# A graph-attention kernel: scores ahead of one-hots, key transposes in mid step, and bucket loads behind long operations

## The chip, the cores and the metric

The kernel runs on one core of a Trainium2 chip, in one launch. The metric is the device time in microseconds (us) of the execution. One core has five instruction streams that run side by side and wait for each other by semaphores: TensorE (PE in the profile; PEld is its weight loads), VectorE (DVE), ScalarE (ACT), GpSimd (POOL) and SyncE (SP, which here only starts DMAs). Each stream is executed in the order in which the program has it.

## What is computed

The program is a small graph network over 6250 nodes and 100,000 edges: graph attention, an expert layer, a graph convolution and a second expert layer. The change lies in the attention alone:

```
h  = (x @ W).reshape(n, 4, 64)               # 4 heads of 64
hl = sum(a_l * h, -1);  hr = sum(a_r * h, -1)
e  = leaky_relu(hl[row] + hr[col], 0.2)
e_max = segment_max(e, row)
ee = exp(e - e_max[row])
att = ee / segment_sum(ee, row)[row]
out = segment_sum(att[:, :, None] * h[col], row)
```

## The kernel before

An earlier stage sorts the edges by destination row into 880 tiles of 128 edges, so that two neighbouring tiles always belong to one block of 128 nodes (a bucket). `attend` takes them in 110 octets of 8 tiles, 4 pairs each. What an octet needs is spread over four steps, and in every step each engine works on several octets at once: `stepped` (L151) takes a list of (lag, body) and calls, in step t, each body for octet t - lag, in the order of the list. That list is the order of an engine's instructions; no scheduler changes it. The loop body is four steps long.

In one step the bodies are:

- GpSimd, `fetch` (octet t): 8 indirect gathers of 128 rows, which wait until ScalarE has weighed the rows that lay in those slots before (`weighed`).
- TensorE: `spread_first` and three more `spread_pair` (octet t-1) spread the keys of a pair over the partitions, 4 matmuls each, into `ps_max`; `look` (t-2) looks up each edge's row value and maximum by 8 small matmuls, which the trace shows as 16 passes; `scatter_first` and three `scatter_pair` (t-3) sum the weighed rows into `ps_sum`; `turn_keys` (t) transposes the keys of the next octet. Before, `turn_keys` is next to last in the list.
- VectorE: four `reduce_pair` (t-1, L992) take the maxima out of `ps_max`; `hots` (t-2, L1024) writes the one-hots for the scatter; `score` (t-2, L1033, L1036 and L1039) makes the scores from what `look` found; `rescale` (t-3, L1049) and four `add` (L1058) bring `ps_sum` into the accumulator; `locate` (t-1, L1019) writes the one-hots for `look`; `follow` (t-1, L998 to L1012) carries the running maximum through six short dependent operations, of which L1008 writes `hlm`, which `look` reads, and the last, L1012, writes `fall`.
- ScalarE: `exponentials` (t-2, L954) waits for `score`; `weigh` (t-2, L961) multiplies 32 row pieces, with `evict` (t, L946, the keys' copy out of PSUM) in between; `falls` (t-1).

The accumulator's address depends on the pair's bucket, a number in memory: `here` (L1042) loads it into a register with `value_load`, once in `rescale` and once in each `add`, five times in a step. An `add` waits for the `add` before it, since both may write the same bucket. `look` waits for a semaphore `chained`, which VectorE raises when it has itself waited for L1008.

Of the kernel before, what the change touches and what calls it, by code (L numbers as in the profile page):

```python
# [5 lines left out]
ALU = mybir.AluOpType  # L6
# [32 lines left out]
HEADS, HD = 4, 64  # L39
# [4 lines left out]
OCTS = ET // OCT  # L44
ODD = OCT // 2
ROWS = 4
# [749 lines left out]
def attend(nc, c):  # L796
# [2 lines left out]
    c.phase = "attend"  # L799
    W = HD + 1  # L800
    sem = lambda name: nc_sem(nc, c, name)
    (copied, passed, turned, evicted, spread, reduced, chain, chained, scaled, located, looked, scoring, scored,
     exped, weighed, oh_made, scattered, added, fallen, rescaled, tables, tabled) = (
        sem(s) for s in ("copied passed turned evicted spread reduced chain chained scaled located looked "
                         "scoring scored exped weighed oh_made scattered added fallen rescaled tables tabled").split())
    emptied = sem("emptied")
    gathered = [sem(f"gathered{k}") for k in range(2 * ROWS)]
# [2 lines left out]
    with ExitStack() as ctx:  # L810
# [55 lines left out]
        @block.tensor  # L866
        def _(pe):
            pe.sem_inc(spread, 2 * ODD)
            pe.sem_inc(scattered, 2 * ODD)
            pe.sem_inc(turned, ROWS)  # L870
            pe.sem_inc(looked, 2)
            for h in range(HEADS):
                last = pe.transpose(ps_sum[0:TILES, h // 2, (h % 2) * P:(h % 2) * P + P],
                                    c.hl[:, :].rearrange("p (t h) -> p t h", h=HEADS)[:, :, h], c.ident[:, :])
            last.then_inc(tables, 1)
            for a in range(2):
                pe.wait_ge(tabled, 2 * a + 1)
                for h in range(HEADS):
                    last = pe.matmul(ps_max[:, h // 2, h % 2, 0:OCTS * 5 // 2], hlt[:, h, :],
                                     c.owner[:, :, :].rearrange("p o j -> p (o j)")[:, a * (OCTS * 5 // 2):(a + 1) * (OCTS * 5 // 2)],  # L880
                                     start=True, stop=True)
                last.then_inc(tables, 1)
            pe.wait_ge(tabled, 5)

            def turn_keys(o, k, turn):
                pe.wait_ge(coded[k], 16 * turn + 16)
                pe.wait_ge(evicted, o + 1)
                for h in range(2):
                    pe.wait_ge(gathered[2 * k + h], DONE * turn + DONE)
                    for m in range(QUAD * h, QUAD * h + QUAD):  # L890
                        last = pe.transpose(ps_key[0:KEYS, m * P:(m + 1) * P],
                                            row[:, OCT * k + m, D + HEADS:RW].bitcast(BF16), c.ident16[:, :])
                last.then_inc(turned, 1)

            def spread_pair(o, k, j):
                pe.wait_ge(reduced, o * ODD + j + 1)
                for h in range(HEADS):
                    last = pe.matmul(ps_max[:, j % 2, h // 2, (h % 2) * 2 * P:(h % 2) * 2 * P + 2 * P],  # L898
                                     c.sel[:, h, :], keys[:, k % 2, j * 2 * P:(j + 1) * 2 * P],
                                     start=True, stop=True)  # L900
                last.then_inc(spread, 1)

            def spread_first(o, k, turn):
                pe.wait_ge(evicted, o + 2)
                spread_pair(o, k, 0)

            def look(o, k, turn):
                pe.wait_ge(chained, o + 1)
                pe.wait_ge(located, o + 3)
                pe.wait_ge(scored, o + 1)  # L910
                for m in range(OCT):
                    last = pe.matmul(ps_look[:, m * 8:m * 8 + 8], oht[:, k % 2, m * P:(m + 1) * P],
                                     hlm[:, :, bass.ds(o * 5 + 1 + m // 2, 1)].rearrange("p e a -> p (e a)"),
                                     start=True, stop=True)
                last.then_inc(looked, 1)

            def scatter_pair(o, k, j):
                pe.wait_ge(added, o * ODD + j + 1)
                for m in (2 * j, 2 * j + 1):
                    pe.wait_ge(weighed, o * OCT + m + ROWS * OCT + 1)  # L920
                    last = pe.matmul(ps_sum[:, j % 2, 0:HEADS * W], oh[:, OCT * (k % 2) + m, :],  # L921
                                     wr[:, k % 2, m].rearrange("p h w -> p (h w)"), start=(m % 2 == 0), stop=(m % 2 == 1))
                last.then_inc(scattered, 1)

            def scatter_first(o, k, turn):
                pe.wait_ge(oh_made, o + 1)
                scatter_pair(o, k, 0)

            pair = lambda body, j: lambda o, k, turn: body(o, k, j)
            stepped(pe, [(1, spread_first), (2, look), (1, pair(spread_pair, 1)), (3, scatter_first),  # L930
                         (1, pair(spread_pair, 2)), (3, pair(scatter_pair, 1)), (1, pair(spread_pair, 3)),
                         (3, pair(scatter_pair, 2)), (0, turn_keys), (3, pair(scatter_pair, 3))], OCTS, ROWS)

        @block.scalar
        def _(act):
# [37 lines left out]
        def _(dve):  # L973
# [19 lines left out]
                                  ps_max[:, j % 2].rearrange("p b (h e) -> p (b h) e", h=2), AX.X, ALU.max  # L993
                                  ).then_inc(reduced, 1)

            def follow(o, k, turn):
                dve.wait_ge(reduced, o * ODD + ODD + 2)
                dve.tensor_tensor(cand[:, :, :, :], pmax[:, k % 2].unsqueeze(2).broadcast_to([P, HEADS, 5, 5]),  # L998
                                  c.other[:, bass.ds(o, 1), :, :].broadcast_to([P, HEADS, 5, 5]), ALU.add
                                  ).then_inc(chain, 1)  # L1000
                dve.wait_ge(chain, 5 * o + 1)
                dve.tensor_reduce(best[:, :, :], cand[:, :, :, :], AX.X, ALU.max).then_inc(chain, 1)
                dve.wait_ge(chain, 5 * o + 2)
                dve.tensor_copy(pmax[:, 1 - k % 2, :, 0], best[:, :, 4]).then_inc(chain, 1)
                dve.tensor_tensor(sums[:, :, :], best[:, :, :], hlm[:, 0:HEADS, bass.ds(o * 5, 5)], ALU.add
                                  ).then_inc(chain, 1)
                dve.wait_ge(chain, 5 * o + 4)
                dve.scalar_tensor_tensor(out=hlm[:, HEADS:2 * HEADS, bass.ds(o * 5, 5)], in0=sums[:, :, :], scalar=0.2,  # L1008
                                         in1=sums[:, :, :], op0=ALU.mult, op1=ALU.max).then_inc(chain, 1)
                dve.wait_ge(chain, 5 * o + 5)  # L1010
                dve.sem_inc(chained, 1)
                dve.tensor_tensor(fall[:, k, 0, :], hlm[:, HEADS:2 * HEADS, bass.ds(o * 5, 1)].rearrange("p h a -> p (h a)"),  # L1012
                                  hlm[:, HEADS:2 * HEADS, bass.ds(o * 5 + 1, 1)].rearrange("p h a -> p (h a)"), ALU.subtract
                                  ).then_inc(scaled, 1)

            def locate(o, k, turn):
                dve.wait_ge(lined[k % 2], 32 * turn + 16 * (k // 2) + 16)
# [20 lines left out]
                dve.wait_ge(scoring, 2 * o + 2)  # L1038
                dve.tensor_tensor(sc[:, k % 2, 2], sc[:, k % 2, 1], seen[:, :, 4:8], ALU.subtract).then_inc(scored, 1)  # L1039

            def here(o, j):
                b = dve.value_load(c.buc_s[0:1, bass.ds(o * ODD + j, 1)], min_val=0, max_val=TILES - 1)  # L1042
                return c.acc[:, bass.ds(b * (HEADS * W), HEADS * W)]

            def rescale(o, k, turn):
                dve.wait_ge(fallen, o + 1)
                dve.wait_ge(added, o * ODD + 2)
                at = here(o, 0).rearrange("p (h w) -> p h w", w=W)
                dve.tensor_tensor(at, at, fall[:, k, 1, :].unsqueeze(2).broadcast_to([P, HEADS, W]), ALU.mult  # L1049
                                  ).then_inc(rescaled, 1)  # L1050

            def add(o, k, j):
                at = here(o, j)
                if j == 0:
                    dve.wait_ge(rescaled, o + 1)
                dve.wait_ge(scattered, o * ODD + j + 2 * ODD + 1)
                dve.wait_ge(added, o * ODD + j + 2)
                dve.tensor_tensor(at, at, ps_sum[:, j % 2, 0:HEADS * W], ALU.add).then_inc(added, 1)  # L1058

            pair = lambda body, j: lambda o, k, turn: body(o, k, j)  # L1060
            stepped(dve, [(1, pair(reduce_pair, 0)), (2, hots), (2, score), (1, pair(reduce_pair, 1)),
                          (3, rescale), (3, pair(add, 0)), (1, pair(reduce_pair, 2)), (1, locate), (3, pair(add, 1)),
                          (1, pair(reduce_pair, 3)), (1, follow), (3, pair(add, 2)), (3, pair(add, 3))],
                    OCTS, ROWS)
            dve.wait_ge(added, PAIRS + 2)


# [1290 lines left out]
```

## Time and profile before

| | before |
|---|---|
| median of 3 runs | 6759.43 us (6755.68 to 6767.75) |
| the profiled execution | 6759.09 us, of which the span of its instructions is 6757.3 us |
| attention, first to last instruction of `attend` | about 1272 us to 2662 us of the span |
| busy share of the whole span: PE, DVE, ACT, POOL | 65%, 57%, 29%, 54% |

The shares are means over stages with different limits, so they don't tell what bounds the attention. For that the trace is asked for the attention alone: the busy time of its middle part, then who waits for whom there, then the instructions of one step in order of time. In a timeline the columns are start, duration, engine, line, operation and how many were merged; in brackets stands how long the engine had been idle before, and what ended that.

### The profile page before, as it was taken

The numbers are of one execution on the slowest core, as the hardware profiler recorded it, in microseconds if no ns is written. First come the engines' busy times: TensorE is split into PE (matmuls) and PEld (weight loads), VectorE is DVE, ScalarE is ACT, GpSimd is POOL, SyncE is SP. The second block draws the span as 40 slices with busy tenths as digits, with TensorE's granted clock in tenths as the row PEclk, the third lists the DMA queues.
The fourth block names the chain that finished last, engine by engine and source line by source line (L and its number), as shares of the span: only waits on it lengthen the run. The fifth ranks groups of instructions, "written<-read, shape, count | busy, mean of one in ns | idle before, by whom it ended". The sixth has DMA issues, their size and how long they took to land. (4 is left out here: it accounts for less than half of the span.)

```text
span 6757.3 us, 99518 instructions
## 1 busy us (share of the span) xinstructions
PE 4399.1 (65%) x18579; PEld 2900.1 (43%) x18579; DVE 3860.3 (57%) x9359; ACT 1992.2 (29%) x6721; POOL 3655.5 (54%) x3556
## 2 busy tenths in 40 slices
PE   2369996677777776597255555576556555526991
PEld 1125553555555555465133433345444433424660
DVE  7999998688888887433544444332444444540005
ACT  0018885477777775121000000031000000001221
POOL 0378886366666663276477777602777777011004
PEclk9799998799999998699688777688666677658995
DMA  2000001444444446321433333402333334232213
GB/s 102 0 1 1 1 1 37 123 113 113 112 112 113 113 111 109 103 62 48 152 102 102 103 103 103 91 0 69 102 103 102 102 102 98 84 117 98 76 57 120
DMA packets 451025, 567.89 MB, mean 84 GB/s; under 512 B 198910, under 2 KB 346494, under 8 KB 450710
## 3 DMA queue, kind: packets, MB, share of 16 engines
q0 software_dynamic: 154144, 359.82, 20.1%
q1 hardware_dynamic: 245769, 155.79, 8.0%
q10 hardware_dynamic: 51052, 51.61, 2.2%
q8 instruction: 22, 0.36, 0.0%
q14 instruction: 38, 0.30, 0.0%
HBM read 474.21 MB, written 99.17 MB: 85 GB/s over the span
## 5 line engine op out<-in xcount | busy, mean ns | idle before, releaser
L773 POOL DMA_INDIRECT conv_sent<-t_x,conv_few x1664 | 1621.9, 975 | 655.7 <-issue 462.6
L1521 PE MATMUL conv_sum<-conv_sent,conv_oh 128*128 128x256 f32 x3328 | 1225.0, 532 | 1065.0 <-DMA conv_sent<-t_x,conv_few 670.3
L1521 PEld LDWEIGHTS conv_sum<-conv_sent,conv_oh 128*128 128x128 f32 x3328 | 842.9, 265 | 1446.4 <-DVE acc_conv L1540 999.4
L1540 DVE TENSOR_TENSOR acc_conv<-acc_conv,conv_sum 128x256 f32 x1664 | 701.2, 421 | 1182.8 <-PE conv_sum L1521 831.2
L861 POOL DMA_INDIRECT attend_rows<-t_h,attend_few x880 | 861.3, 979 | 482.3 <-issue 254.0
L961 ACT ACTIVATE attend_wr<-attend_rows,attend_wr 128x64 f32<-128x64 f32 x3520 | 863.3, 333 | 3.6
L271 POOL DMA_INDIRECT slots_dst<-sort_few x544 | 705.1, 1296 | 181.6 <-issue 156.0
L787 ACT COPY conv_few<-idx_d 128x4 int32 (+1 forms) x416 | 80.5, 193 | 2073.6 <-DMA conv_sent<-t_x,conv_few 2073.6
L509 PE MATMUL sort_acc<-sort_hot,sort_l 128*128 128x440 f16 x3128 | 647.1, 348 | 0.0
L921 PE MATMUL attend_ps_sum<-attend_wr,attend_oh 128*128 128x260 f32 x1760 | 540.3, 435 | 89.0 <-DVE acc_heads L1058 89.0
L992 DVE TENSOR_REDUCE attend_pmax<-attend_ps_max 128x4 f32<-128x1024 f32 x440 | 536.8, 1220 | 4.0 <-PE attend_ps_max L898 2.1
L898 PE MATMUL attend_ps_max<-attend_keys,sel 128*128 128x256 bf16 x1760 | 301.6, 300 | 198.2 <-DVE attend_pmax L992 130.3
L921 PEld LDWEIGHTS attend_ps_sum<-attend_wr,attend_oh 128*128 128x128 f32 x1760 | 338.2, 214 | 176.2 <-ACT attend_wr L961 90.4
L509 PEld LDWEIGHTS sort_acc<-sort_hot,sort_l 128*128 128x128 f16 x3128 | 250.6, 96 | 250.9 <-issue 6.4
L407 DVE TENSOR_SCALAR sort_hot<-iota,sort_ptile 128x880 f16<-128x880 f16 x782 | 350.7, 448 | 0.0
L451 ACT ACTIVATE sort_l<-sort_lo,sort_pay 128x128 f16<-128x128 f16 x782 | 314.0, 402 | 111.0 <-DVE sort_lo L405 11.5
L2154 DVE TENSOR_TENSOR experts_y<-experts_ps_y,experts_b 128x256 f32<-128x256 f32 x64 | 27.2, 424 | 541.3 <-PE experts_ps_y L2118 541.3
L898 PEld LDWEIGHTS attend_ps_max<-attend_keys,sel 128*128 128x128 bf16 x1760 | 167.7, 112 | 348.4 <-DVE attend_pmax L992 301.2
L792 DVE TENSOR_TENSOR conv_oh<-iota,loc_d 128x512 f32<-128x512 f32 x416 | 286.2, 688 | 29.7 <-issue 18.8
L452 ACT ACTIVATE sort_l<-sort_lo,sort_pay 128x128 f16<-128x128 f16 x782 | 301.6, 386 | 0.0
L1312 POOL DMA_INDIRECT slots_dst<-experts_few x238 | 249.9, 1050 | 79.5 <-issue 68.3
L1058 DVE TENSOR_TENSOR acc_heads<-acc_heads,attend_ps_sum 128x260 f32 x440 | 186.5, 424 | 181.0 <-issue 85.7
(434 smaller groups left out, 6261.3 us busy)
## 6 DMA issues: line engine op xcount, KB each, us to landing
attend_line<-locals SPq DMA_DIRECT2D x110, 256.0 KB, 3.3
conv_sent<-t_x,conv_few POOLq DMA_INDIRECT x1664, 2.7
experts_w<-in_L_ffn_w_dram SPq DMA_DIRECT2D x16, 1024.0 KB, 10.1
attend_rows<-t_h,attend_few POOLq DMA_INDIRECT x880, 2.8
slots_dst<-sort_few POOLq DMA_INDIRECT x544
slots_in<-zeros SPq DMA_DIRECT2D x1, 8192.0 KB
experts_x<-slots_in SPq DMA_DIRECT2D x8, 1024.0 KB, 5.8
slots_out<-experts_y POOLq DMA_DIRECT2D x8, 896.0 KB
```

The lines of the kernel that those rows point to most:

```text
L271: pool.indirect_dma_start(out=c.slots_dst[:, :], in_=few[:, s, k, 1:3], in_offset=None, out_offset=bass.IndirectOffsetOnAxis(ap=few[:, s, ...
L407: dve.tensor_scalar(hot[:, k, :], c.iota16[0:EP, :], ptile[:, bass.ds(t, 1)], None, ALU.is_equal)
L451: nc.scalar.activation(l12[:, k, 0, :], lo1[:, k, :], ACT.Copy, scale=pay1[:, bass.ds(t, 1)])
L509: pe.matmul(acc[:, a, 0:HALF], l12[:, k, m, :], hot[:, k, a * HALF:(a + 1) * HALF], start=False, stop=False)
L773: pool.indirect_dma_start(out=ring[:, QUAD * h + k, :], out_offset=None, in_=table[:, :], in_offset=bass.IndirectOffsetOnAxis(ap=few[:, h, ...
L861: pool.indirect_dma_start(out=row[:, OCT * k + m, 0:TW], out_offset=None, in_=c.t_h[:, :], in_offset=bass.IndirectOffsetOnAxis(ap=few[:, k ...
L898: last = pe.matmul(ps_max[:, j % 2, h // 2, (h % 2) * 2 * P:(h % 2) * 2 * P + 2 * P], c.sel[:, h, :], keys[:, k % 2, j * 2 * P:(j + 1) * 2 ...
L921: last = pe.matmul(ps_sum[:, j % 2, 0:HEADS * W], oh[:, OCT * (k % 2) + m, :], wr[:, k % 2, m].rearrange("p h w -> p (h w)"), start=(m % 2 ...
L961: last = nc.scalar.activation(wr[:, k % 2, m, h, 0:HD], row[:, OCT * k + m, h * HD:(h + 1) * HD], ACT.Copy, scale=wr[:, k % 2, m, h, HD:W])
L992: dve.tensor_reduce(pmax[:, k % 2, :, 1 + j], ps_max[:, j % 2].rearrange("p b (h e) -> p (b h) e", h=2), AX.X, ALU.max).then_inc(reduced, 1)
L1521: pe.matmul(ps_sum[:, QUAD * (k % 2) + m, 0:D], oh[:, QUAD * k + m, :], sent[:, QUAD * k + m, :], start=True, stop=True).then_inc(scattere ...
L1540: dve.tensor_tensor(here, here, ps_sum[:, QUAD * (k % 2) + m, 0:D], ALU.add).then_inc(added, 1)
```

## The change

Five things are done. VectorE's list puts `score` ahead of `hots`. The bucket loads are taken out of `rescale` and `add`: `find_first` loads the first bucket after `hots`, and `find_rest` the other three in a row after `locate` (four loads in a step in place of five). `follow` is cut in three: part 0 ends with `sums` (L1005 before, L1016 after), part 1 (`hlm`, L999 after) stands between the third and the fourth `add`, and part 2 (`fall`, L1004 after) behind the fourth. `look` waits for `chain` itself, and `chained` is gone. TensorE's list puts `turn_keys` behind `scatter_first`.

```
             def look(o, k, turn):
-                pe.wait_ge(chained, o + 1)
+                pe.wait_ge(chain, 5 * o + 5)
...
-            stepped(pe, [(1, spread_first), (2, look), (1, pair(spread_pair, 1)), (3, scatter_first),
+            stepped(pe, [(1, spread_first), (2, look), (1, pair(spread_pair, 1)), (3, scatter_first), (0, turn_keys),
                          (1, pair(spread_pair, 2)), (3, pair(scatter_pair, 1)), (1, pair(spread_pair, 3)),
-                         (3, pair(scatter_pair, 2)), (0, turn_keys), (3, pair(scatter_pair, 3))], OCTS, ROWS)
+                         (3, pair(scatter_pair, 2)), (3, pair(scatter_pair, 3))], OCTS, ROWS)
...
-            def follow(o, k, turn):
+            def follow(o, k, part):
+                if part == 1:
+                    dve.wait_ge(chain, 5 * o + 4)
+                    dve.scalar_tensor_tensor(out=hlm[:, HEADS:2 * HEADS, bass.ds(o * 5, 5)], in0=sums[:, :, :], scalar=0.2,
+                                             in1=sums[:, :, :], op0=ALU.mult, op1=ALU.max).then_inc(chain, 1)
+                    return
+                if part == 2:
+                    dve.wait_ge(chain, 5 * o + 5)
+                    dve.tensor_tensor(fall[:, k, 0, :], hlm[:, HEADS:2 * HEADS, bass.ds(o * 5, 1)].rearrange("p h a -> p (h a)"),
...
+                    return
...
-                dve.wait_ge(chain, 5 * o + 5)
-                dve.sem_inc(chained, 1)
...
-            def here(o, j):
+            place = {}
+
+            def find(o, j):
                 b = dve.value_load(c.buc_s[0:1, bass.ds(o * ODD + j, 1)], min_val=0, max_val=TILES - 1)
-                return c.acc[:, bass.ds(b * (HEADS * W), HEADS * W)]
+                place[j] = c.acc[:, bass.ds(b * (HEADS * W), HEADS * W)]
+
+            def find_first(o, k, turn):
+                find(o, 0)
+
+            def find_rest(o, k, turn):
+                for j in range(1, ODD):
+                    find(o, j)
...
             def add(o, k, j):
-                at = here(o, j)
+                at = place[j]
...
-            stepped(dve, [(1, pair(reduce_pair, 0)), (2, hots), (2, score), (1, pair(reduce_pair, 1)),
-                          (3, rescale), (3, pair(add, 0)), (1, pair(reduce_pair, 2)), (1, locate), (3, pair(add, 1)),
-                          (1, pair(reduce_pair, 3)), (1, follow), (3, pair(add, 2)), (3, pair(add, 3))],
-                    OCTS, ROWS)
+            stepped(dve, [(1, pair(reduce_pair, 0)), (2, score), (2, hots), (3, find_first), (1, pair(reduce_pair, 1)),
+                          (3, rescale), (3, pair(add, 0)), (1, pair(reduce_pair, 2)), (1, locate), (3, find_rest),
+                          (3, pair(add, 1)), (1, pair(reduce_pair, 3)), (1, pair(follow, 0)), (3, pair(add, 2)),
+                          (1, pair(follow, 1)), (3, pair(add, 3)), (1, pair(follow, 2))], OCTS, ROWS)
```

VectorE at the end of a step, from `sums` on, before the change (TENSOR_LOAD is the bucket load; ISA and REGISTER_ALU are register arithmetic and waits):

```order
L1005 TENSOR_TENSOR attend_sums<-attend_best,attend_hlm 128x20
L1007 REGISTER_ALU
L1008 ISA
L1008 SCALAR_TENSOR_TENSOR attend_hlm<-attend_sums 128x4x5
L1010 REGISTER_ALU
L1012 ISA
L1012 TENSOR_TENSOR attend_fall<-attend_hlm 128x4
L1042 ISA
L1042 TENSOR_LOAD buc_s
L1042 ISA x2
...
L1058 TENSOR_TENSOR acc_heads<-acc_heads,attend_ps_sum 128x260
```

The same place after the change:

```order
L1016 TENSOR_TENSOR attend_sums<-attend_best,attend_hlm 128x20
...
L1070 TENSOR_TENSOR acc_heads<-acc_heads,attend_ps_sum 128x260
L998 REGISTER_ALU
L999 ISA
L999 SCALAR_TENSOR_TENSOR attend_hlm<-attend_sums 128x4x5
...
L1070 TENSOR_TENSOR acc_heads<-acc_heads,attend_ps_sum 128x260
L1003 REGISTER_ALU
L1004 ISA
L1004 TENSOR_TENSOR attend_fall<-attend_hlm 128x4
```

`hlm` now stands one addition later and `fall` two additions later, and no load stands among them.

VectorE in mid step, between `locate` and the second `add`, before the change:

```order
L1019 TENSOR_SCALAR attend_oht<-attend_line,pidx 128x1024
L1042 ISA
L1042 TENSOR_LOAD buc_s
L1042 ISA x2
L1056 REGISTER_ALU
L1057 REGISTER_ALU
L1058 ISA
L1058 TENSOR_TENSOR acc_heads<-acc_heads,attend_ps_sum 128x260
```

The same place after the change:

```order
L1022 TENSOR_SCALAR attend_oht<-attend_line,pidx 128x1024
L1047 ISA
L1047 TENSOR_LOAD buc_s
L1047 ISA x3
L1047 TENSOR_LOAD buc_s
L1047 ISA x3
L1047 TENSOR_LOAD buc_s
L1047 ISA x2
L1068 REGISTER_ALU
L1070 ISA
L1070 TENSOR_TENSOR acc_heads<-acc_heads,attend_ps_sum 128x260
```

Three loads stand here in place of one; the two others of the step's old five are those that stood ahead of the third and the fourth `add`.

TensorE from `spread_first` on, after the change (`attend_ps_key` is `turn_keys`, `attend_ps_look` is `look`, `attend_ps_max` a spread, `attend_ps_sum` a scatter):

```order
L912 MATMUL attend_ps_look<-attend_hlm,attend_oht 128x8 x2
L896 REGISTER_ALU
L898 MATMUL attend_ps_max<-attend_keys,sel 128x256 x4
L918 ISA
L920 ISA
L921 MATMUL attend_ps_sum<-attend_wr,attend_oh 128x260
L920 REGISTER_ALU
L921 MATMUL attend_ps_sum<-attend_wr,attend_oh 128x260
L891 MATMUL attend_ps_key<-ident,attend_rows 28x128 x8
L896 REGISTER_ALU
L898 MATMUL attend_ps_max<-attend_keys,sel 128x256 x4
```

The eight transposes now stand ahead of the third spread; before, they stood behind the third scatter.

## Rows read from the trace of the kernel before

**Rows 1.** The page's first part: busy us, share of the span, instructions.
```profile
PE 4399.1 (65%) x18579; PEld 2900.1 (43%) x18579; DVE 3860.3 (57%) x9359; ACT 1992.2 (29%) x6721; POOL 3655.5 (54%) x3556
```

**Rows 2.** Mid attention: length; busy PE, PEld, DVE, ACT, POOL; granted clock, DMA share, GB/s.
```profile
1350.00:2550.00 1200.00, 934.70 (x5463) 662.53 (x5461) 970.52 (x1950) 889.01 (x3512) 762.95 (x779) 0.92 0.44 112
```

**Rows 3.** Waits in the same 1200 us: total us, times, longest.
```profile
DVE acc_heads L1058 <- issue: 78.8, 98, 0.9
ACT attend_wr L954 <- DVE attend_sc L1039: 306.4, 97, 3.3
POOL attend_rows L861 <- ACT attend_wr L961: 217.1, 98, 2.4
```

**Rows 4.** Timeline of VectorE, one whole step.
```profile
1909.84 1.22 DVE L992 TENSOR_REDUCE attend_pmax<-attend_ps_max 128x4 f32<-128x1024 f32 x1
1910.98 1.22 DVE L1024 TENSOR_TENSOR attend_oh<-iota,loc_s 128x1024 f32<-128x1024 f32 x1
1912.11 0.19 DVE L1033 TENSOR_TENSOR attend_sc<-attend_ps_look,attend_rows 128x32 f32<-128x32 f32 x1
...
1912.66 1.22 DVE L992 TENSOR_REDUCE attend_pmax<-attend_ps_max 128x4 f32<-128x1024 f32 x1
1913.80 0.42 DVE L1049 TENSOR_TENSOR acc_heads<-acc_heads,attend_fall 128x260 f32 x1
1914.48 0.43 DVE L1058 TENSOR_TENSOR acc_heads<-acc_heads,attend_ps_sum 128x260 f32 x1 [0.26 <-DVE acc_heads L1049]
1914.82 1.22 DVE L992 TENSOR_REDUCE attend_pmax<-attend_ps_max 128x4 f32<-128x1024 f32 x1
1915.96 0.74 DVE L1019 TENSOR_SCALAR attend_oht<-attend_line,pidx 128x1024 f32<-128x1024 f16 x1
1916.61 0.42 DVE L1058 TENSOR_TENSOR acc_heads<-acc_heads,attend_ps_sum 128x260 f32 x1
1916.95 1.22 DVE L992 TENSOR_REDUCE attend_pmax<-attend_ps_max 128x4 f32<-128x1024 f32 x1
1918.31 0.26 DVE L998 TENSOR_TENSOR attend_cand<-attend_pmax,other 128x100 f32<-128x100 f32 x1
...
1919.02 0.25 DVE L1005 TENSOR_TENSOR attend_sums<-attend_best,attend_hlm 128x20 f32<-128x20 f32 x1
1919.41 0.18 DVE L1008 SCALAR_TENSOR_TENSOR attend_hlm<-attend_sums 128x20 f32 x1
1919.85 0.17 DVE L1012 TENSOR_TENSOR attend_fall<-attend_hlm 128x4 f32 x1 [0.25 <-DVE attend_hlm L1008]
1920.78 0.42 DVE L1058 TENSOR_TENSOR acc_heads<-acc_heads,attend_ps_sum 128x260 f32 x1 [0.76 <-issue]
1921.71 0.42 DVE L1058 TENSOR_TENSOR acc_heads<-acc_heads,attend_ps_sum 128x260 f32 x1 [0.51 <-DVE acc_heads L1058]
1922.21 1.23 DVE L992 TENSOR_REDUCE attend_pmax<-attend_ps_max 128x4 f32<-128x1024 f32 x1
```

**Rows 5.** Timeline of TensorE and ScalarE in and behind the same step.
```profile
1916.11 0.62 PE L891 MATMUL attend_ps_key<-ident,attend_rows 128*28 128x128 bf16 x8
...
1917.86 0.98 ACT L946 COPY attend_keys<-attend_ps_key 28x1024 bf16<-28x1024 bf16 x1
...
1919.82 1.95 PE L912 MATMUL attend_ps_look<-attend_hlm,attend_oht 128*128 x16 [0.23 <-DVEq L1011]
...
1921.63 0.60 PE L898 MATMUL attend_ps_max<-attend_keys,sel 128*128 128x256 bf16 x4
...
1922.06 1.04 PE L921 MATMUL attend_ps_sum<-attend_wr,attend_oh 128*128 128x260 f32 x4
```

**Rows 6.** Timeline of VectorE in the attention's last steps: a load with nothing long ahead.
```profile
2652.90 0.19 DVE L1039 TENSOR_TENSOR attend_sc<-attend_sc,attend_ps_look 128x32 f32<-128x32 f32 x1
2653.71 0.43 DVE L1049 TENSOR_TENSOR acc_heads<-acc_heads,attend_fall 128x260 f32 x1 [0.63 <-issue]
```

**Rows 7.** Timeline of TensorE near the attention's end: one lookup at the lower clock.
```profile
2637.54 3.42 PE L912 MATMUL attend_ps_look<-attend_hlm,attend_oht 128*128 128x8 f32 x16
```

More of the change, by code:

```diff
@@ L801, in attend @@
     sem = lambda name: nc_sem(nc, c, name)
-    (copied, passed, turned, evicted, spread, reduced, chain, chained, scaled, located, looked, scoring, scored,
+    (copied, passed, turned, evicted, spread, reduced, chain, scaled, located, looked, scoring, scored,
      exped, weighed, oh_made, scattered, added, fallen, rescaled, tables, tabled) = (
-        sem(s) for s in ("copied passed turned evicted spread reduced chain chained scaled located looked "
+        sem(s) for s in ("copied passed turned evicted spread reduced chain scaled located looked "
                          "scoring scored exped weighed oh_made scattered added fallen rescaled tables tabled").split())
@@ L994, in reduce_pair @@
                                   ).then_inc(reduced, 1)
-            def follow(o, k, turn):
+            def follow(o, k, part):
[7 more added lines that the diff above has]
+                    dve.tensor_tensor(fall[:, k, 0, :], hlm[:, HEADS:2 * HEADS, bass.ds(o * 5, 1)].rearrange("p h a -> p (h a)"),
+                                      hlm[:, HEADS:2 * HEADS, bass.ds(o * 5 + 1, 1)].rearrange("p h a -> p (h a)"),
+                                      ALU.subtract).then_inc(scaled, 1)
+                    return
                 dve.wait_ge(reduced, o * ODD + ODD + 2)
@@ L1006, in follow @@
                                   ).then_inc(chain, 1)
-                dve.wait_ge(chain, 5 * o + 4)
-                dve.scalar_tensor_tensor(out=hlm[:, HEADS:2 * HEADS, bass.ds(o * 5, 5)], in0=sums[:, :, :], scalar=0.2,
-                                         in1=sums[:, :, :], op0=ALU.mult, op1=ALU.max).then_inc(chain, 1)
-                dve.wait_ge(chain, 5 * o + 5)
-                dve.sem_inc(chained, 1)
-                dve.tensor_tensor(fall[:, k, 0, :], hlm[:, HEADS:2 * HEADS, bass.ds(o * 5, 1)].rearrange("p h a -> p (h a)"),
-                                  hlm[:, HEADS:2 * HEADS, bass.ds(o * 5 + 1, 1)].rearrange("p h a -> p (h a)"), ALU.subtract
-                                  ).then_inc(scaled, 1)
             def locate(o, k, turn):
@@ L1047, in rescale @@
                 dve.wait_ge(added, o * ODD + 2)
-                at = here(o, 0).rearrange("p (h w) -> p h w", w=W)
+                at = place[0].rearrange("p (h w) -> p h w", w=W)
                 dve.tensor_tensor(at, at, fall[:, k, 1, :].unsqueeze(2).broadcast_to([P, HEADS, W]), ALU.mult
```

## The prediction, made before the changed kernel was run

> **What bounds the kernel now.** I read the page's first lines, then the busy times of mid attention, then the waits there, then one step in order of time. The page shows no engine near full [rows 1], which says little over stages with different limits. In the 1200 us of mid attention VectorE is busiest, 971 us or 81% [rows 2], and some 97.5 steps lie in them (98 and 97 waits of one per step) [rows 3]: a step is 12.3 us. The other engines wait for VectorE, directly or not: ScalarE 306 us for the scores and GpSimd 217 us for ScalarE, 3.2 and 2.2 us in a step [rows 3]. So GpSimd by itself would need 12.3 - 2.2 = 10.1 us a step and ScalarE 9.1, and neither is the limit. The timeline shows that VectorE's stream is a chain without slack: each operation starts when the one before has left or a short stall is over [rows 4]. The starts there give the step as a sum: first reduction to one-hots 1.14, to scores 1.13, to second reduction 0.55, to rescale 1.14, to first add 0.68, to third reduction 0.34, to locate 1.14, to second add 0.65, to fourth reduction 0.34, to the maximum's chain 1.36, to sums 0.71, to hlm 0.39, to fall 0.44, to third add 0.93, to fourth add 0.93, to the next first reduction 0.50: 12.37 us. What the change can win is what isn't work in this sum, and the largest of it stands at the end: 0.76 us of issue ahead of the third add and 0.51 ahead of the fourth [rows 4], the first of which alone is 78.8 us in 98 steps [rows 3].
>
> **The end of the step.** After the change sums is followed by the third add, whose bucket is already in a register. It waits for nothing that is late: start 0.25 behind sums, the length of sums. hlm follows at the pitch of an add, 0.34 (second add to fourth reduction [rows 4]), at +0.59; its wait for sums is long over. The fourth add waits for the third to be complete; rescale to first add is the same pattern, an operation and one that waits for it, and takes 0.68 [rows 4], so +0.93. fall follows at +1.27 and the first reduction 0.10 later (the last of the three scores starts 0.10 before the reduction behind it), at +1.37. Before, this stretch took 0.39 + 0.44 + 0.93 + 0.93 + 0.50 = 3.19. Taken alone that wins 1.82 us a step.
>
> **What comes late then: the lookup.** The scores stood behind the one-hots, 1.14 us later. Now they stand directly behind the first reduction and need look, which needs hlm. Before, look started 0.41 behind hlm (1919.41 to 1919.82), part of it the relay through VectorE's own wait and the semaphore chained [rows 4, 5]. The relay goes; a direct wait can't start before hlm ends, 0.18. I take 0.30 and keep 0.20 to 0.41 for the range. look takes 1.95 [rows 5] and 0.10 passes until VectorE sees it. So the scores start 0.59 + 0.30 + 1.95 + 0.10 = 2.94 behind sums, where the first reduction would have let them start at 1.37 + 1.14 = 2.51: a new stall of 0.43. The one-hots no longer cover it, and what is queued behind the waiting scores is VectorE's whole stream.
>
> From the scores on the work is that of before: 0.55 to the one-hots, 1.13 to the second reduction, and from there to sums 1.14 + 0.68 + 0.34 + 1.14 + 0.65 + 0.34 + 1.36 + 0.71 = 6.36. The sum is 2.94 + 0.55 + 1.13 + 6.36 = **10.98 us** before the loads are paid.
>
> **The bucket loads.** find_first stands behind the one-hots (1.22 us), and one load with all around it has 0.81 with nothing ahead [rows 6]: hidden, else it costs that. find_rest puts three loads between locate and the second add. One load's price: fall to third add is 0.93 with one address, load, two waits and issue; sums to hlm is 0.39 with one wait and issue and no load [rows 4]; so 0.54 or more, and at most the 0.81 [rows 6]. I take 0.67, three are 2.0, and with 0.25 for the add's own waits 2.25. What covers it depends on how far VectorE's sequencer runs ahead of its engine. It is held at the first add, which waits for rescale; from there it has 0.25 of its own (estimate from the same spacings) to pass the third reduction and locate. If it may do so, the second add can issue 2.50 behind the first, where the engine is free 0.34 + 1.14 + 0.65 = 2.13 behind [rows 4]: a stall of 0.37. The row that bears on it is locate to second add: 0.65, while the same load and waits take 0.93 with no cover, so the sequencer was at least 0.28 ahead [rows 4]. If it were never more than that, the stall is 2.25 - 0.28 - 0.65 = 1.32. Ends 0 (loads at 0.54) and 1.32; I take 0.40, nearer the full run-ahead, since in the row the engine was never seen waiting there.
>
> The Trainium skill (Advanced Engine Details and Errata, Engine Queue Depths) gives VectorE a queue of 8 instructions. By it the sequencer passes two queued operations freely and the stall is the 0.37; without it the 1.32 is open. The row shows only the 0.28 and can't decide between them.
>
> **TensorE's side.** turn_keys is 0.62 us [rows 5] and now stands ahead of the third spread. After look the second spread and first scatter end 1.3 us later (1921.77 to 1923.10), turn_keys takes 0.62 and some 0.3 of issue, the spread 0.6: ready some 2.9 behind look. The third reduction wants it at 0.10 + 0.55 + 1.13 + 1.14 + 0.68 + 0.34 = 3.94. It is hidden with 1 us to spare; without that it would cost up to 0.9. What turn_keys waits for is older than its new place: the keys' copy ended at 1918.84, 3 us before the scatter at 1922.06 [rows 5], and an octet's gathers follow the weighing that ScalarE does two steps earlier. ScalarE's copy of the keys started 5.75 behind the scores and took 0.98 [rows 4, 5]; the first spread follows and ends near 7.5, and the next look can't start before 8.04 + 0.59 + 0.30 = 8.9. GpSimd and ScalarE, with 10.1 and 9.1, stay below the new step.
>
> **The clock.** The granted clock averages 0.92 [rows 2], so with levels of 2.4 and 1.2 GHz some 16% of the stretch is at the lower one. A whole look there takes 3.42 in place of 1.95 [rows 7], 1.47 more. Before, 1.14 us of one-hots hid most of that; now it is on the path: 0.16 x 1.47 = 0.24 on average, and I take 0.20 (range 0 to 0.4), as gaps on TensorE shrink a little.
>
> **The sum.** 10.98 + 0.40 + 0.20 = 11.58 us against 12.3: 0.74 less. About 107 of the 110 octets run in such steps; the rest is ramp. 107 x 0.74 = 79 us. The profiled execution took 6759.1 (span 6757.3), 0.3 below the median; 6759.1 - 79 = **6680 us**. Nothing else in the program changes.
>
> **Rivals.** (a) The loads are hidden and the clock costs nothing: 10.98, 107 x 1.34 = 143 less, 6616. For it: the 0.54 price; against it: three loads in a row. (b) The loads aren't hidden: 10.98 + 1.32 + 0.20 = 12.50, 0.2 a step more, 6780, or no change if half the clock term is saved. The trace would show the second add idle some 1.3 behind locate. For it: no row shows a larger run-ahead than 0.28. (c) Slower by the clock: look now gates VectorE, and if steps fall to 1.2 GHz more often each costs 1.47 in look and, with the 2.6 us of work between look and the third spread's end up to doubled, at most 1.6 in that spread, of which I take 1.0. With 11.38 at full clock the gain is gone when (12.3 - 11.38) / 2.47 = 37% of the steps are hit, a granted clock near 0.81. At 60% the step is 12.86 and the time 6819. Against it: TensorE's work is the same in a shorter step. (d) The step is not VectorE's: something that now waits 2 us for it would end last at once, and the time stays at 6755 to 6760. Against it: the 10.1 and 9.1.
>
> **How the numbers follow.** Two runs of this kernel can't be told apart below about 0.2%, 13.5 us. The forecast, 6645 to 6715, has 0.60; (a) down to 6610 has 0.14; between the forecast and no change, loads half hidden, 6715 to 6745, 0.10; (b) 0.07, half of it within 0.2% and half slower; (c) 0.05; (d) 0.04. Faster 0.60 + 0.14 + 0.10 = 0.84, same 0.075, slower 0.085. Leaving out 0.16 above and a few hundredths below, the range is 6615 to 6740.
>
> **What would show it.** In the changed trace: a step near 11.6; third and fourth adds with no idle by issue, 0.34 to 0.68 apart; an idle of some 0.4 on VectorE ahead of the scores, ended by look; an idle of some 0.4 ahead of the second add; GpSimd's wait for ScalarE near 1.5 a step and ScalarE's for the scores near 2.5. If the second add waits 1 us or more, the load term is wrong; if the scores wait 1 us or more, the lookup or clock term is; if VectorE waits for a spread, TensorE's slack is.

## The result, and the profile after

| | before | after |
|---|---|---|
| median of 4 runs | 6758.66 us (6755.68 to 6767.75) | 6710.23 us (6705.67 to 6714.72) |
| ratio, with 95% interval | | 0.9926 (0.9909 to 0.9943) |
| span of the profiled execution | 6757.3 us | 6703.8 us |
| one step in mid attention | 12.32 us | 11.77 us |

The kernel is 48 us faster, 0.74%. The forecast was 6680 in a range from 6615 to 6740: the sign and the range held, and the gain was 0.6 of the 79 us that the sum gave. The step is the mean over 92 and 97 steps, from the starts of `rescale` in the timelines between 1350 and 2500 us. The attention accounts for the difference: from the first `rescale` to the last it took 1336 us and takes 1281 us, 55 us less, where the spans of the two profiled executions differ by 53.5.

The page's first part of the kernel after answers to [rows 1], the row of mid attention to [rows 2] (its stretch is 50 us shorter, the columns are the same):

```profile
PE 4427.0 (66%) x18579; PEld 2944.6 (44%) x18579; DVE 3873.8 (58%) x9359; ACT 2003.1 (30%) x6721; POOL 3700.8 (55%) x3556
```

```profile
1350.00:2500.00 1150.00, 913.47 (x5470) 684.78 (x5471) 988.84 (x1957) 899.55 (x3517) 803.96 (x784) 0.90 0.47 118
```

VectorE's share rose from 81% to 86%, and the granted clock fell from 0.92 to 0.90. The waits in that stretch (us in total, times, longest) answer to [rows 3]:

```profile
DVE attend_sc L1036 <- PE attend_ps_look L912: 39.7, 77, 1.2
DVE acc_heads L1070 <- PE attend_ps_sum L921: 31.8, 53, 0.7
DVE acc_heads L1070 <- issue: 19.5, 45, 0.7
...
DVE attend_pmax L992 <- PE attend_ps_max L898: 6.6, 18, 0.7
...
ACT attend_wr L954 <- DVE attend_sc L1042: 208.2, 98, 2.8
...
POOL attend_rows L861 <- ACT attend_wr L961: 122.0, 86, 1.6
```

The third and fourth additions no longer wait for issue (time in which the engine waited for nothing that the profile shows). In their place VectorE waits for the lookup ahead of the scores and, ahead of the second addition, for a scatter or for issue; 18 times a reduction waits for its spread. GpSimd and ScalarE still have 1.2 and 2.1 us to spare in a step, so VectorE's stream is the limit as before. One step of its timeline answers to [rows 4], and below it stands the lookup that belongs to it:

```profile
1913.00 0.43 DVE L1070 TENSOR_TENSOR acc_heads<-acc_heads,attend_ps_sum 128x260 f32 x1 [0.19 <-DVE acc_heads L1061]
1913.34 1.22 DVE L992 TENSOR_REDUCE attend_pmax<-attend_ps_max 128x4 f32<-128x1024 f32 x1
1914.48 0.74 DVE L1022 TENSOR_SCALAR attend_oht<-attend_line,pidx 128x1024 f32<-128x1024 f16 x1
1915.72 0.42 DVE L1070 TENSOR_TENSOR acc_heads<-acc_heads,attend_ps_sum 128x260 f32 x1 [0.50 <-issue]
...
1918.13 0.18 DVE L1016 TENSOR_TENSOR attend_sums<-attend_best,attend_hlm 128x20 f32<-128x20 f32 x1
1918.43 0.43 DVE L1070 TENSOR_TENSOR acc_heads<-acc_heads,attend_ps_sum 128x260 f32 x1
1918.77 0.17 DVE L999 SCALAR_TENSOR_TENSOR attend_hlm<-attend_sums 128x20 f32 x1
1919.00 0.42 DVE L1070 TENSOR_TENSOR acc_heads<-acc_heads,attend_ps_sum 128x260 f32 x1
1919.34 0.16 DVE L1004 TENSOR_TENSOR attend_fall<-attend_hlm 128x4 f32 x1
1919.42 1.22 DVE L992 TENSOR_REDUCE attend_pmax<-attend_ps_max 128x4 f32<-128x1024 f32 x1
1921.07 0.19 DVE L1036 TENSOR_TENSOR attend_sc<-attend_ps_look,attend_rows 128x32 f32<-128x32 f32 x1 [0.44 <-PE attend_ps_look L912]
...
1921.52 0.19 DVE L1042 TENSOR_TENSOR attend_sc<-attend_sc,attend_ps_look 128x32 f32<-128x32 f32 x1
1921.73 1.23 DVE L1027 TENSOR_TENSOR attend_oh<-iota,loc_s 128x1024 f32<-128x1024 f32 x1
```

```profile
1919.09 1.95 PE L912 MATMUL attend_ps_look<-attend_hlm,attend_oht 128*128 x16 [1.24 <-DVE attend_hlm L999]
```

From sums to the first reduction there are 1.29 us where there were 3.19. What is new are two holes: 0.50 us of issue ahead of the second addition, where the three loads stand, and 0.44 us ahead of the scores, ended by the lookup.

### The profile page after: what moved, and what is told of

It reads as the page before. It is cut to its first block and busy times, and to the rows that moved or that the text cites. A ratio compares the mean times of both kernels' runs of the same rounds, so it can differ in the third digit from the quotient of the medians.

```text
span 6703.8 us, 99072 instructions
## 1 busy us (share of the span) xinstructions
PE 4427.0 (66%) x18579; PEld 2944.6 (44%) x18579; DVE 3873.8 (58%) x9359; ACT 2003.1 (30%) x6721; POOL 3700.8 (55%) x3556
## 5 line engine op out<-in xcount | busy, mean ns | idle before, releaser
L1533 PE MATMUL conv_sum<-conv_sent,conv_oh 128*128 128x256 f32 x3328 | 1276.9, 550 | 1016.0 <-DMA conv_sent<-t_x,conv_few 641.6
L1533 PEld LDWEIGHTS conv_sum<-conv_sent,conv_oh 128*128 128x128 f32 x3328 | 867.5, 273 | 1424.8 <-DVE acc_conv L1552 999.3
L861 POOL DMA_INDIRECT attend_rows<-t_h,attend_few x880 | 901.0, 1024 | 388.0 <-issue 255.8
L912 PE MATMUL attend_ps_look<-attend_hlm,attend_oht 128*128 (+1 forms) x1760 | 227.2, 265 | 131.2 <-DVE attend_hlm L999 131.2
L912 PEld LDWEIGHTS attend_ps_look<-attend_hlm,attend_oht 128*128 128x128 f32 x1760 | 217.8, 201 | 161.6 <-issue 154.7
```

The source lines that it names most:

```text
L861: pool.indirect_dma_start(out=row[:, OCT * k + m, 0:TW], out_offset=None, in_=c.t_h[:, :], in_offset=bass.IndirectOffsetOnAxis(ap=few[:, k ...
L1533: pe.matmul(ps_sum[:, QUAD * (k % 2) + m, 0:D], oh[:, QUAD * k + m, :], sent[:, QUAD * k + m, :], start=True, stop=True).then_inc(scattere ...
```

## The experiments

Twelve kernels, each with the kernel before on the same chip. Ratios are to that, with 95% intervals; "a step" is the mean in mid attention, worked out from the starts in the timelines as above, for e1 to e12 between 1350 and 2450 us. The second column says which kernel the edit starts from, the kernel before or the changed one (after). In the edits `seek(j)` stands for `(3, pair(seek, j))`, the load of the bucket of pair j.

| run | from | edit | ratio | step, us |
|---|---|---|---|---|
| the change | before | all | 0.9926 (0.9909 to 0.9943) | 11.77 |
| e1 | after | one-hots ahead of scores, load behind scores | 0.9958 (0.9941 to 0.9974) | 11.95 |
| e2 | after | one load behind each long operation | 0.9844 (0.9828 to 0.9861) | 11.16 |
| e3 | after | the three loads twice | 1.0283 (1.0266 to 1.0300) | 14.10 |
| e4 | after | transposes late | 0.9901 (0.9884 to 0.9917) | 11.58 |
| e5 | after | one-hots, load, scores | 0.9932 (0.9916 to 0.9949) | 11.91 |
| e6 | after | e5 and e2 | 0.9773 (0.9757 to 0.9789) | 10.77 |
| e7 | after | e6, transposes late | 0.9771 (0.9755 to 0.9788) | 10.73 |
| e8 | before | one load behind each long operation | 0.9831 (0.9815 to 0.9847) | 11.05 |
| e9 | after | e5, transposes late | 0.9835 (0.9819 to 0.9852) | 11.12 |
| e10 | before | scores ahead of one-hots | 1.0004 (0.9995 to 1.0014) | 12.35 |
| e11 | before | the chain in three pieces | 0.9969 (0.9958 to 0.9979) | 12.12 |
| e12 | before | the loads as the change has them | 0.9888 (0.9871 to 0.9904) | 11.52 |

**What do the three loads in a row cost?** Two runs move one thing each.

```
e2: after hots, seek(0); after the second reduction, seek(1); after locate, seek(2); after the fourth reduction, seek(3)
-... (2, hots), (3, find_first), ... (1, locate), (3, find_rest), ...
+... (2, hots), (3, pair(seek, 0)), (1, pair(reduce_pair, 1)), (3, pair(seek, 1)), ... (1, locate), (3, pair(seek, 2)), ...
+    (1, pair(reduce_pair, 3)), (3, pair(seek, 3)), ...
```

> The changed kernel with its four bucket loads one behind each long operation (one-hots, second reduction, locate, fourth reduction) in place of one and three. Theory A (three loads in a row behind locate hold VectorE's sequencer): locate to second add falls from 1.29 us to about 0.66, the step from 11.77 to about 11.2, time about 6650. Theory B (the second add waits for the second scatter on TensorE, and the loads only fill that wait): the gap ahead of the second add stays near 0.6 and the time near 6710.

```
e3:
                 for j in range(1, ODD):
                     find(o, j)
+                    find(o, j)
```

> The changed kernel with each of the three loads behind locate done twice: six in a row. Theory A (the loads are on the path): three more loads at 0.54 to 0.81 us each add 1.6 to 2.4 us a step, 107 x 2.0 = 214 us, time about 6920; the difference over three gives the price of one load. Theory B (TensorE's scatter sets that add): nothing up to half a microsecond a step, time 6710 to 6760.

Theory A held in both. e2: 6648 us where some 6650 were expected, and locate to second add fell from 1.29 to 0.76 us on average. e3: 6948, the gap 3.13 us, so three more loads took 1.84 us there and one load 0.61; against the 42 steps of the changed kernel in which issue and not the scatter ended that gap (1.20 us) it is 0.64. The step grew by more, 2.33 us, since the stall ahead of the scores rose from 0.52 to 1.00 us as well, with steps at a low clock in nearly all cases. VectorE's timelines around locate (L1022), first of e2, then of e3:

```profile
1908.95 0.74 DVE L1022 TENSOR_SCALAR attend_oht<-attend_line,pidx 128x1024 f32<-128x1024 f16 x1
1909.61 0.42 DVE L1073 TENSOR_TENSOR acc_heads<-acc_heads,attend_ps_sum 128x260 f32 x1
```

```profile
1916.75 0.74 DVE L1022 TENSOR_SCALAR attend_oht<-attend_line,pidx 128x1024 f32<-128x1024 f16 x1
1919.85 0.42 DVE L1071 TENSOR_TENSOR acc_heads<-acc_heads,attend_ps_sum 128x260 f32 x1 [2.36 <-issue]
```

One load hides behind locate, wholly in this step and all but 0.1 us on average; six in a row leave VectorE idle for 2.36 us.

**Is the scores' stall worth undoing?** In the changed kernel the scores start 1.65 us behind the first reduction where 1.14 would do.

```
e1:
-(1, pair(reduce_pair, 0)), (2, score), (2, hots), (3, find_first), ...
+(1, pair(reduce_pair, 0)), (2, hots), (2, score), (3, find_first), ...
```

> The changed kernel with one part undone: the one-hots stand ahead of the scores again. Theory A (VectorE's stream sets the step, and the scores now stall on the lookup): in the trace of the changed kernel the first reduction is followed by the scores after 1.65 us where 1.14 would do, so with the one-hots as cover some 0.5 us of stall go, and 0.1 more between scores and one-hots. Step 11.77 - 0.6 = 11.2 us, time 6710 - 107 x 0.6 = about 6646. Theory B (earlier scores are what the change gains by, through ScalarE's earlier start): the step gets longer by up to 0.5 us, time 6710 to 6760.

6725 us: the number of theory B, but not its reason. The stall on the lookup was gone from the trace, 0.2 us in all, as theory A has it. My edit had left the load behind the scores, though, and these are short. VectorE's timeline of e1:

```profile
1919.22 0.19 DVE L1042 TENSOR_TENSOR attend_sc<-attend_sc,attend_ps_look 128x32 f32<-128x32 f32 x1
...
1920.06 1.23 DVE L992 TENSOR_REDUCE attend_pmax<-attend_ps_max 128x4 f32<-128x1024 f32 x1 [0.65 <-issue]
```

The second reduction comes 0.84 us behind the last score, 0.10 in the kernel before: the load lay bare. So the run didn't test what it was meant to, and e5 puts the load behind the one-hots.

```
e5:
-(1, pair(reduce_pair, 0)), (2, score), (2, hots), (3, find_first), ...
+(1, pair(reduce_pair, 0)), (2, hots), (3, find_first), (2, score), ...
```

> The changed kernel with the one-hots first, the first bucket load behind them, and then the scores. In the run with the one-hots first the scores' stall on the lookup was gone (0.2 us in all) but the load, now behind the short scores, lay bare: last score to second reduction 0.84 us in place of 0.10. Theory A (that load ate what the stall gave back): with the load behind the one-hots both are covered, the step is the changed kernel's 11.77 less 0.5 for the stall and 0.1 for the wait between scores and one-hots, about 11.15, time about 6645. Theory B (a later start of ScalarE, as the scores come 1.1 us later in the step, is what costs): the step stays above 11.7 and the time near 6720.

6717 us, where theory A said 6645. Both covers were there (last score to second reduction 0.17 us on average; one-hots to scores 1.34, 1.13 in most steps), but now VectorE waits elsewhere, for the third spread. One step of e5 at the lower clock (granted 0.51 on average from 1913 to 1923 us, so nearly all of it at 1.2 GHz), first TensorE, then VectorE:

```profile
1914.49 3.58 PE L912 MATMUL attend_ps_look<-attend_hlm,attend_oht 128*128 x16 [0.50 <-DVE attend_hlm L999]
1917.92 1.01 PE L898 MATMUL attend_ps_max<-attend_keys,sel 128*128 128x256 bf16 x4
1918.73 1.94 PE L921 MATMUL attend_ps_sum<-attend_wr,attend_oh 128*128 128x260 f32 x4
1920.60 1.03 PE L891 MATMUL attend_ps_key<-ident,attend_rows 128*28 128x128 bf16 x8
1921.56 1.03 PE L898 MATMUL attend_ps_max<-attend_keys,sel 128*128 128x256 bf16 x4
```

```profile
1920.72 0.42 DVE L1070 TENSOR_TENSOR acc_heads<-acc_heads,attend_ps_sum 128x260 f32 x1 [0.19 <-PE attend_ps_sum L921]
1922.63 1.23 DVE L992 TENSOR_REDUCE attend_pmax<-attend_ps_max 128x4 f32<-128x1024 f32 x1 [1.48 <-PE attend_ps_max L898]
```

The lookup takes 3.58 us in place of 1.95, and spread, scatter and transposes take 1.0, 1.9 and 1.0 in place of 0.6, 1.0 and 0.6. The third spread (1921.56) is queued behind the transposes, and the reduction waits 1.48 us for it. I sorted the steps by whether a spread of four took over 0.85 us or a lookup over 2.3 us, as a mark of the low clock. The mark misses steps in which the clock was low during other matmuls only, so the last two columns sort by the granted clock that the trace records: 1.00 from one rescale to the next, or lower for a part:

| kernel | steps without the mark | with it | at 1.00 (steps) | lower for a part (steps) |
|---|---|---|---|---|
| before | 12.31 us | 12.33 us | 12.31 us (47) | 12.33 us (45) |
| after | 11.66 | 11.86 | 11.57 (13) | 11.80 (84) |
| e5 | 11.39 | 12.40 | 10.93 (19) | 12.17 (72) |
| e9 | 10.96 | 11.19 | 10.87 (20) | 11.19 (78) |

The kernel before doesn't feel the clock, and e5 pays over 1 us on average in a step with a low clock. At 1.00 its step is as short as e9's, to 0.1 us, and its third reduction doesn't wait; in the other steps it waits 0.76 us. Whether the transposes' place is the cause was tried both ways:

```
e4 (from after) and e9 (from e5):
-... (3, scatter_first), (0, turn_keys), (1, pair(spread_pair, 2)), ...
+... (3, scatter_first), (1, pair(spread_pair, 2)), ... (3, pair(scatter_pair, 2)), (0, turn_keys), (3, pair(scatter_pair, 3))
```

> The changed kernel with the key transposes at their old place behind the third scatter. Theory A (the transposes are hidden at either place): time 6705 to 6715. Theory B (in mid step they delay the third spread, for which the third reduction waits 0.11 us a step on average in the changed kernel, above all where TensorE has the lower clock): 0.1 us a step less, time about 6700. Theory C (their early place is what lets the keys' copy and the first spread be ready for the lookup): the lookup starts later and the time rises above 6720.

> One-hots, first load, scores (as in the run that came out at 6717), and the key transposes back at their old place. In that run the third reduction waited 0.60 us a step for the third spread, behind which stand the transposes, and steps with a low clock on TensorE took 12.4 us where the others took 11.4. Theory A (the transposes in mid step turn the low clock into VectorE's wait): with them late that wait goes, the step falls from 11.91 to about 11.3, time about 6650. Theory B (the later scores themselves cost it): the time stays near 6717.

e4: 6689, some 17 us below the changed kernel by the ratios (0.9901 to 0.9926), with intervals that overlap. By its sign that is theory B's, and VectorE no longer waits for a spread; theory C is out. e9 decides: 6649 as theory A said, 67 us below e5 with nothing changed but the transposes' place. The waits of VectorE for a spread between 1350 and 2450 us, in e5 and then in e9:

```profile
DVE attend_pmax L992 <- PE attend_ps_max L898: 56.4, 69, 1.5
```

```profile
DVE attend_pmax L992 <- PE attend_ps_max L898: 7.4, 26, 0.4
```

**The parts alone, in the kernel before.**

```
e8: e2's four places for the loads          e12: (2, hots), seek(0), (2, score), ... (1, locate), seek(1), seek(2), seek(3)
e10: (2, score), (2, hots)                  e11: follow in three pieces as in the change; look waits for chain; loads as before
```

> The kernel before with one part alone: its five bucket loads become four, one behind each long operation (one-hots, second reduction, locate, fourth reduction); the maximum's chain, the order of scores and one-hots and the transposes stay as before. Theory A (the loads at the end of the step are most of the cost): fall to third add falls from 0.97 to about 0.35, third to fourth add from 0.98 to 0.60, rescale to first add from 0.72 to 0.53, together 1.2 us a step, time about 6630, below the changed kernel. Theory B (the gain comes from spreading the chain, and the loads only fill its waits): at most 0.4 us a step, 6715 to 6755.

> The kernel before with one part alone: scores ahead of one-hots. Theory A (the scores stall on the lookup only once the end of the step is shorter): between the row maximum and the scores there are still 3.9 us of VectorE's work, more than the lookup's 2.4, so no stall and no gain: 6750 to 6765. Theory B (an earlier start of ScalarE is worth something by itself): 10 us or more faster.

> The kernel before with one part alone: the maximum's chain in three pieces between the additions, the lookup waiting for the chain itself; each addition still loads its bucket as before. Theory A (the chain's waits are hidden behind the additions whether or not these load): sums to hlm 0.36 and hlm to fall 0.43 go, less what the pieces still take, 0.3 to 0.5 us a step, time 6705 to 6725. Theory B (the loads in the additions now stand bare in their place): within 15 us of 6757.

> The kernel before with the bucket loads alone as the change has them: the first behind the one-hots, three in a row behind locate; chain, scores and transposes as before. From the gaps: 0.72, 0.38 and 0.18 us less at the third, fourth and first addition, 0.60 more behind locate, so 12.32 - 0.68 = 11.64 us a step and about 6757 - 73 = 6684, below the changed kernel's 6704 (by its ratio). If the time stays above 6704, the chain's split carries the change's gain and not the loads.

e8 came out at 6642 (some 6630 expected), with gaps at or below those of its theory A: fall to third add 0.25, third to fourth 0.57, rescale to first add 0.53. e10 at 6763 lies within its theory A. e12 came out at 6683 (6684 expected); every wait ahead of its second addition ends by issue, so the three loads alone make that gap 1.19 us on average (between 1350 and 2450 us):

```profile
DVE acc_heads L1060 <- issue: 42.5, 96, 0.6
```

e11 came out at 6738, 21 us faster, which neither of its theories had: it is above the 6725 that were the top of theory A and 19 below the 6757 of theory B. In e11 the loads stand bare in the additions: from sums to the third add 1.01 us and from hlm to the fourth 0.86, where the changed kernel takes 0.26 and 0.25. In e8 the third and fourth additions follow fall at once (the timeline merges the two):

```profile
1912.60 0.17 DVE L1012 TENSOR_TENSOR attend_fall<-attend_hlm 128x4 f32 x1 [0.26 <-DVE attend_hlm L1008]
1912.90 0.99 DVE L1060 TENSOR_TENSOR acc_heads<-acc_heads,attend_ps_sum 128x260 f32 x2
```

So the loads' move alone, in the change's own form, wins 76 us, more than the whole change; the scores' move alone wins nothing.

**Together.**

> One-hots, first load, scores as in the run above, and the other loads one behind each long operation. Theory A (VectorE's stream is still the limit): 11.16 us of the run with the loads spread less 0.6 is 10.55, 107 x 0.6 = 64 us less than 6648, about 6585. Theory B (GpSimd's gathers, 10.1 to 10.4 us a step, or the loop of scores, weighing, keys' copy, first spread and lookup become the limit): a step of 10.8 to 11.0 and 6610 to 6635, with VectorE waiting for a spread or for the lookup.

> The kernel above with the key transposes at their old place. Theory A (they delay the third spread and the second scatter when the clock is low, as the 17 us between the changed kernel and the run with late transposes say): 10 to 20 us faster than the kernel above. Theory B (in the shorter step their early place is what readies the keys for the next lookup): 10 us slower or more.

e6 (one-hots, load, scores, and the loads spread) took 6605 us, 10.77 us a step: 5 us below the range of its theory B and 20 above theory A's 6585. Theory B's sign is in the trace, VectorE waiting for a spread (28.5 us in 36 waits). e7, with the transposes late, took 6603, and the difference is within the noise; neither of its theories' sizes is seen. e7 is the fastest kernel of the study, 0.9771. GpSimd's wait for ScalarE is nearly gone in it; the keys' transposes now wait for gathers at times (between 1350 and 2450 us):

```profile
POOL attend_rows L861 <- ACT attend_wr L961: 40.0, 112, 5.0
```

```profile
PE attend_ps_key L891 <- DMA attend_rows<-t_h,attend_few: 43.5, 24, 6.8
```

In 102 steps GpSimd has 0.4 us a step to spare, and the gathers come near to being the limit. The longest of these waits fall in the attention's last steps, from 2400 to 2460 us here, where the DMA engines are busy 0.98 to 1.00 of the time against 0.52 in mid attention; the kernel before shows 0.99 to 1.00 from 2560 to 2600 us. In e8 and e9 one step there takes 29 us, so a kernel's time is not just its number of steps times the step of mid attention.

That e7 keeps the chain in pieces and e8 does not, and is 40 us faster for it (6603 to 6642), shows that the pieces are worth more once no load stands among them. The transposes' early place costs e6 as it costs e5, step by step: 10.40 us in the 65 steps at a clock of 1.00 and 11.45 in the 36 others, in which the third reduction waits 0.67 us. In e7's 60 steps with a lower clock it waits 0.09, and their median is 10.49. But e6's profile has fewer such steps (granted clock 0.94 in mid attention, e7's 0.91), and e7 has three steps of 12.9 to 15.8 us in which the transposes wait 2.4 to 4.5 us for gathers; so the two come out alike. Why the lower clock is rarer in e6's profile I can't settle, and each is one profiled execution.

## Why the prediction was right, and where its sum was off

The bound was right: VectorE's stream sets the step, and the step shortened by what the timeline of before shows as stalls. The step went on to fall to 11.16 and 10.77 us when only VectorE's order was changed further (e2, e6), so rival (d) is out. By the terms, forecast against the mean of the trace after:

| term, us a step | forecast | measured |
|---|---|---|
| sums to first reduction (mean before 3.11) | 1.37 | 1.35 |
| stall of the scores on the lookup, clock included | 0.43 + 0.20 | 0.52 |
| last score to one-hots | 0.10 | 0.21 |
| stall behind locate, three loads | 0.40 | 0.63 |
| rescale to first add | 0.68 | 0.53 |
| third reduction waits for the spread | 0 | 0.11 |
| the step | 11.58 | 11.77 |

Three terms came out too short by 0.45 us together (one-hots, loads, spread), and two too long by 0.26 (the lookup's stall, and rescale to first add, which the sum left as it was). That the second group hid more than half of the first is luck. Of the 31 us between the 79 forecast and the 48 measured, some 20 are the 0.19 us a step; the profiled execution that the step is read from was 5 us below its kernel's median, and the rest is not worked out.

**The end of the step** was read right, to 0.02 us: third add, hlm, fourth add and fall as the sum has them.

**The lookup** became the new wait, ahead of the scores, as forecast, and 0.52 is within its range. In the steps at a clock of 1.00 the stall is 0.43, the forecast's own number; the clock adds 0.09 on average and not 0.20. hlm to look took 0.32 (1918.77 to 1919.09), 0.30 was taken. What I didn't draw from it: the order of scores and one-hots is itself a part of the change, and it buys nothing. e10 shows it at 1.0004 alone, and with the loads and the chain changed it costs some 40 us (e9 to e4, 6649 to 6689 by medians); together with the early transposes it costs the change 61 us (e9 against the change, 6649 to 6710 by medians, 0.9835 to 0.9926 by ratios).

**The stall behind locate** is the row that was mis-sized most, 0.40 for 0.63, and not all of it is the loads: VectorE waited for the second scatter 53 times there. The loads alone make the gap 1.19 us (e12), a stall of 0.53, and 0.10 is left to the scatter; with the transposes late (e4) it is 1.18 in place of 1.29. The price of one load was 0.61 to 0.64 (e3), near the 0.67 taken. The run-ahead was less free than I took it: the second add came 2.72 us behind the first in the step above, against 2.50. With three loads at 0.61 and the forecast's 0.25 for the add's own waits, the sequencer reached the first load some 0.64 behind the first add, not 0.25, or 0.84 ahead of locate (an estimate; no run measures the sequencer itself). That is three times the 0.28 that the kernel before showed, and the stall is half of the 1.32 of rival (b), which is out; so is rival (a), since the loads aren't hidden.

The Trainium skill's queue of 8 on VectorE (Advanced Engine Details and Errata, Engine Queue Depths) agrees with this run-ahead in kind: by the estimate the loads began while the third reduction ran and locate was still to run. The Trainium skill's floor of about 600 ns for `tensor_load` (DMA: Bandwidth & Descriptors, Latency and other measured facts) agrees with the 0.61 to 0.64 of e3.

**TensorE's side** is the step of the prediction that failed. I charged the low clock to the lookup alone and called the transposes hidden with 1 us to spare, from rows at full clock. There it holds: in the 13 steps of the kernel after at a clock of 1.00 the third reduction waits 0.03 us. In the 84 others it waits 0.12, and in those of e5, where VectorE asks for the third spread earlier, 0.76. The second scatter, which also stands behind the transposes now, isn't in the sum at all; it is the 0.10 that the loads leave of the stall behind locate. So rival (c)'s mechanism was at work, at a far smaller price than the 2.47 us a step that it was given: 11.80 against 11.57 us.

**The loads' place, not the chain's,** carries the gain, which the sum didn't separate: alone they win 76 us (e12) or, one behind each long operation, 114 us (e8); the chain alone 21 us (e11). Three runs lead from the kernel before to the change, one part more at each: the loads (e12, 0.9888), the chain in pieces (e9, 0.9835), the scores ahead of the one-hots (e4, 0.9901), and the early transposes, which make the change (0.9926). The first two win 76 and 36 us, and the last two give back 45 and 17, the 17 with intervals that overlap. A part's worth depends on the others: early transposes cost 67 us where the one-hots come first (e9 to e5).

## What to carry to other kernels

When a stream without slack has short register loads in it, put each behind a long operation of its own: here one load was all but free there, and three in a row outlasted their cover. An operation that waits for another engine wants the longest independent work between the cause and itself; moving it forward gave that cover away here, and the earlier result won nothing (e10). Before calling work on TensorE hidden, take its times at both clocks that the trace shows, since work that had 1 us to spare at one was waited for at the other.

## What the runs showed of the hardware

A bucket load into a register held VectorE's instruction stream for 0.61 to 0.64 us, measured by doubling three of them. A load between an operation and the one that waits for it also delayed that wait: rescale to first add took 0.72 us with a load in between (0.64 in e10) and 0.53 without (e8, e12 and the change alike), though the trace of the kernel before puts that gap down to the wait for rescale alone.
